# A chain between attention and experts: dummies, early ranks, a gather by tiles, and a rearranged prologue

## The diff under test

In the prologue VectorE fills the values' buffer in two halves, one before the statistics and one behind the fourth normalised tile; the epsilon of the first half of the variances is added ahead of the third tile's statistics, and the key weights are loaded apart from the query weights and ahead of them. A weighing goes by key tile and waits for the mask only at the diagonal one. The tail gets seven sets of dummy matmuls of 256 columns ("warm"), and two new uses of the banks: "spread" turns the first expert's affinities of tiles 0 to 2, which are compared and counted ahead of the last group's; the last tile's follow when its affinity is there. The gather waits for each tile's one-hot by itself. The turning of the residual's halves comes behind the first gather.

```diff
@@ -52,8 +52,11 @@
...
 FINISH_AFTER = {1: [("gates", 0)], 3: [("shift", 0)], 4: [("heads", 0)], 5: [("normed", 0)], 6: [("project", 0)],
-                8: [("centred", 0), ("heads", 1)], 9: [("route", 0), ("normed", 1)], 10: [("project", 1)]}
-TAIL = [("heads", 2), ("centred", 1), ("normed", 2), ("route", 1), ("project", 2), ("centred", 2), ("route", 2)]
+                8: [("centred", 0), ("heads", 1)], 9: [("route", 0), ("normed", 1)], 10: [("project", 1), ("warm", 0)]}
+TAIL = [("warm", 1), ("heads", 2), ("centred", 1), ("warm", 2), ("normed", 2), ("route", 1), ("warm", 3), ("project", 2),
+        ("warm", 4), ("spread", 0), ("centred", 2), ("warm", 5), ("route", 2), ("count", 0), ("warm", 6)]
+DUMMIES = (5, 2, 2, 2, 3, 2, 5)
...
@@ -285,7 +291,8 @@
...
             sp.dma_start(wmod_sb[:, 0:2 * D], wmod[:, 0:2 * D]).then_inc(in_mod, 16)
-            sp.dma_start(attn_sb[:, 0:4, :], attn_w[:, 0:4, :]).then_inc(in_qk, 16)
+            sp.dma_start(attn_sb[:, 2:4, :], attn_w[:, 2:4, :]).then_inc(in_k, 16)
+            sp.dma_start(attn_sb[:, 0:2, :], attn_w[:, 0:2, :]).then_inc(in_q, 16)
             sp.dma_start(rope_sb[:, 0, :, :], rope[:, 0, :, :]).then_inc(in_rope[0], 16)
...
@@ -464,7 +471,7 @@
...
             when_full(act, "v", 0)
-            act.wait_ge(blanks, 4)
+            act.wait_ge(blanks, 7)
             for jj in range(2):
...
@@ -556,8 +563,6 @@
...
                      x2[:, :, 0:HALF].rearrange("p (n c) d -> p c n d", n=2)).then_inc(own_ready, 1)
-            act.wait_ge(halves_turned, 1)
-            act.copy(x2_halves[:, :], bank[:, 4, 0:S // 2]).then_inc(halves_ready, 1)
             def take_gathered(e):
...
@@ -572,6 +577,8 @@
...
             take_gathered(0)
+            act.wait_ge(halves_turned, 1)
+            act.copy(x2_halves[:, :], bank[:, 4, 0:S // 2]).then_inc(halves_ready, 1)
             act.wait_ge(parts_turned, 1)
...
@@ -615,11 +622,13 @@
...
-            pe.wait_ge(in_qk, 16)
+            pe.wait_ge(in_k, 16)
             for half, columns in enumerate(HALVES):
...
                     when_free(pe, name, half)
+                    if name == "q" and half == 0:
+                        pe.wait_ge(in_q, 16)
                     pe.matmul(bank[:, bank_of(name, half), 0:S // 2], attn_sb[:, m, :], h_t[:, columns],
...
@@ -700,10 +709,13 @@
...
                     t, sets = UNITS[u]
-                    pe.wait_ge(masked, u + 1)
-                    for n, j in enumerate(sets):
-                        column = (j // 2 - pairs) * 128
-                        for kt in range(t + 1):
+                    for i in range(RT):
+                        when_read(pe, "exp", u, i)
+                    for kt in range(t + 1):
+                        if kt == t:
+                            pe.wait_ge(masked, u + 1)
+                        for n, j in enumerate(sets):
+                            column = (j // 2 - pairs) * 128
                             for i in range(RT):
...
@@ -759,7 +771,40 @@
...
                                          start=True, stop=True)
-                last.then_inc(full[k], 1)
+                elif name == "warm":
+                    for n in range(DUMMIES[g]):
+                        last = pe.matmul(bank[:, k, 0:256], ident_b[:, :], ident_b[:, :].unsqueeze(1).to_broadcast([128, 2, 128]),
+                                         start=True, stop=True)
+                        if n == 0:
+                            last.then_inc(free[k], 1)
+                elif name == "spread":
+                    pe.wait_ge(aff_ready, 2)
+                    for t in range(T - 1):
+                        last = pe.transpose(tiles_of(k)[:, t, :], affinity[:, t, 0:1].to_broadcast([128, 128]), ident[:, :])
+                elif name == "count":
+                    pe.wait_ge(consts, 4)
+                    pe.wait_ge(beats_early, 1)
+                    for j in range(T - 1):
+                        count_tile(bank[:, k, j:j + 1], 0, j)
+                if name != "count":
+                    last.then_inc(full[k], 1)
+            def count_tile(out_column, e, j):
+                for i in range(j + 1):
+                    last = pe.matmul(out_column, beats[:, e % 2, i, (j - i) * 128:(j - i + 1) * 128], ones_b[:, :],
+                                     start=(i == 0), stop=(i == j))
+                return last
+            def finish_first_ranks():
+                pe.wait_ge(aff_ready, 3)
+                pe.wait_ge(beats_early, 1)
+                pe.transpose(tiles_of(bank_of("spread", 0))[:, T - 1, :], affinity[:, T - 1, 0:1].to_broadcast([128, 128]),
+                             ident[:, :]).then_inc(aff_spread, 1)
...
@@ -822,23 +867,20 @@
...
                 pe.wait_ge(beats_ready, e + 1)
-                if e:
-                    pe.wait_ge(rank_steps, 2 * e)
+                if e >= 2:
+                    pe.wait_ge(rank_steps, 2 * e - 1)
                 for j in range(T):
-                    for i in range(j + 1):
-                        last = pe.matmul(bank[:, 1, j:j + 1],
-                                         beats[:, e % 2, i, (j - i) * 128:(j - i + 1) * 128], ones_b[:, :],
-                                         start=(i == 0), stop=(i == j))
+                    last = count_tile(bank[:, 1, j:j + 1], e, j)
                 last.then_inc(counted, 1)
...
-                pe.wait_ge(onehot_ready, e + 1)
                 if e == 0:
...
                 for t in range(T):
+                    pe.wait_ge(onehot_ready, T * e + t + 1)
                     for n in range(PARTS):
...
@@ -915,15 +957,19 @@
...
+            finish_first_ranks()
+            warm_up(WARM_UP[2], bank_of("warm", 6))
+            pe.wait_ge(beats_ready, 1)
+            count_tile(bank[:, bank_of("count", 0), T - 1:T], 0, T - 1).then_inc(full[bank_of("count", 0)], 1)
+            last_ranks = (bank_of("spread", 0), bank_of("count", 0))
             for k in range(ROTATING):
+                if k not in last_ranks:
+                    pe.wait_ge(free[k], TOTAL[k])
+            spread_affinity(1)
+            for k in last_ranks:
                 pe.wait_ge(free[k], TOTAL[k])
-            pe.wait_ge(aff_ready, 3)
-            spread_affinity(0)
+            gather(0)
             turn_halves()
-            warm_up(WARM_UP[2], 3)
-            count(0)
-            spread_affinity(1)
-            gather(0)
             for e in range(E):
...
@@ -944,11 +990,18 @@
...
             dve.memset(maxima[:, :, :], 0.0).then_inc(blanks, 1)
-            dve.memset(v_sb[:, :, :, :], 0.0).then_inc(blanks, 1)
-            dve.wait_ge(blanks, 2)
-            for jj in range(2):
-                of_heads = v_sb[:, :, :, :].rearrange("p t (h n) w -> p (t h) n w", n=2)
-                dve.memset(of_heads[:, :, jj, 16 * jj + HD:16 * jj + HD + 1], 1.0).then_inc(blanks, 1)
+            dve.memset(beaten_early[:, :], 0.0).then_inc(blank_count, 1)
+            def fill_values(half):
+                tiles = slice(half * T // 2, (half + 1) * T // 2)
+                dve.memset(v_sb[:, tiles, :, :], 0.0).then_inc(blanks, 1)
+                dve.wait_ge(blanks, 3 * half + 2)
+                for jj in range(2):
+                    of_heads = v_sb[:, tiles, :, :].rearrange("p t (h n) w -> p (t h) n w", n=2)
+                    dve.memset(of_heads[:, :, jj, 16 * jj + HD:16 * jj + HD + 1], 1.0).then_inc(blanks, 1)
+            fill_values(0)
             dve.wait_ge(in_x, 16)
...
@@ -963,28 +1016,33 @@
...
+            def normalise(t):
+                dve.wait_ge(rstd_ready, 1 + t // 2)
+                dve.tensor_scalar(xn[:, 0, t, :], x_sb[:, t, :], moments[:, 0, t, 0:1], rstd[:, 0, t:t + 1],
+                                  ALU.subtract, ALU.mult).then_inc(xn_ready, 1)
+            def take_modulation(n, k, at):
+                dve.tensor_copy(modulate[:, n, 0:1], bank[:, k, at:at + 1]).then_inc(mod_ready, 1)
+                return dve.tensor_scalar(modulate[:, n, 1:2], bank[:, k, at + 1:at + 2], 1.0, None, ALU.add)
             statistics(0)
...
             aggregate(1)
+            add_epsilon(0)
             statistics(2)
-            add_epsilon(0)
             statistics(3)
...
             add_epsilon(1)
-            def take_modulation(n, k, at):
-                dve.tensor_copy(modulate[:, n, 0:1], bank[:, k, at:at + 1]).then_inc(mod_ready, 1)
-                return dve.tensor_scalar(modulate[:, n, 1:2], bank[:, k, at + 1:at + 2], 1.0, None, ALU.add)
-            for t in range(T):
-                dve.wait_ge(rstd_ready, 1 + t // 2)
-                dve.tensor_scalar(xn[:, 0, t, :], x_sb[:, t, :], moments[:, 0, t, 0:1], rstd[:, 0, t:t + 1],
-                                  ALU.subtract, ALU.mult).then_inc(xn_ready, 1)
-                if t == 1:
-                    when_full(dve, "modulation", 0)
-                    take_modulation(0, bank_of("modulation", 0), 0).then_inc(free[bank_of("modulation", 0)], 1)
+            normalise(0)
+            normalise(1)
```

(58 more changed lines are left out.)

## What the kernel has to compute

```python
mod = (silu(c) @ wmod).reshape(4, 6, 1, -1)
sa, ca, ga, sb, cb, gb = (mod[:, i] for i in range(6))   # ga, gb: magnitude at least 0.25
h = layernorm(x) * (1 + ca) + sa
x = x + ga * attention(h, Wq, Wk, Wv, Wo)                # rope, causal softmax
h = layernorm(x) * (1 + cb) + sb
affinity = softmax(h @ gate_w.T).transpose(0, 2, 1)      # [4, 8, 512]
gating, idx = top_k(affinity, 128)
x_in = h[b, idx]
x_e = (silu(x_in @ w_gate.T) * (x_in @ w_up.T)) @ w_down.T
x = x + gb * zeros.at[b, idx].add(gating * x_e)
```

## Where the time went without the edit

| | before |
|---|---|
| median of 3 runs | 125.69 us |
| the profiled execution: its own time | 125.38 us |
| its span on the slowest core | 123.6 us |
| spans of the 8 cores | 122.3 to 123.6 us |
| mean granted TensorE clock | 0.944 to 0.953 |
| PE busy | 103.4 us (84%) |
| DVE busy | 77.8 us (63%) |
| ACT busy | 54.0 us (44%) |
| POOL busy | 33.6 us (27%) |
| chain that ended last, by engine | PE 70%, DVE 15%, issue 6%, ACT 5%, POOL 1% |

### Its profile

The page is one execution under the profiler, slowest core; times in us unless marked ns, Lnnn a source line. Parts: engine busy times, 40 slices in busy tenths (PEclk is TensorE's granted clock), DMA queues, the critical chain, the costliest instruction groups (busy, mean ns, idle before and its releaser), DMA issues.

```text
span 123.6 us, 4386 instructions; the slowest of 8 cores (122.3 to 123.6 us)
## 1 busy us (share of the span) xinstructions
PE 103.4 (84%) x1795; PEld 84.6 (68%) x1795; DVE 77.8 (63%) x265; ACT 54.0 (44%) x124; POOL 33.6 (27%) x86
## 2 busy tenths in 40 slices
PE   0389988899999789979993643899999999999971
PEld 0368768778877377766882432558988998999960
DVE  5837496749675385984615152557878879879331
ACT  4534587162755525617468224506324334333410
POOL 6320660321472202041242416400033033033210
PEclk9999999999999999999999655559999999999999
DMA  3880000165227881525000000000000000000001
GB/s 98 213 234 7 0 5 0 21 204 144 73 43 220 260 277 61 149 78 211 5 0 0 0 5 0 0 0 0 5 3 5 0 0 5 0 0 5 0 3 42
DMA packets 2611, 7.35 MB, mean 59 GB/s; under 512 B 416, under 2 KB 928, under 8 KB 2592
## 3 DMA queue, kind: packets, MB, share of 16 engines
q1 hardware_dynamic: 2448, 7.07, 19.2%
q10 hardware_dynamic: 144, 0.01, 0.1%
HBM read 6.95 MB, written 0.13 MB: 57 GB/s over the span
## 4 chain that ended last, share of the span: by engine, by line
PE 70%; DVE 15%; issue 6%; ACT 5%; POOL 1%; DVEq 0%; POOLq 0%; ACTq 0%
PE bank L653 9%; PE bank L634 8%; PE bank L709 7%; PE bank L883 6%; PE bank L871 6%; DVE maxima L1025 6%; PE bank L623 4%; PE bank L843 4%; PE bank L688 3%; PE bank L638 3%; PE bank L913 3%; PE bank L897 3%; PE bank L593 2%; ACT probs L483 2%; PE bank L829 2%
## 5 line engine op out<-in xcount | busy, mean ns | idle before, releaser
L1025 DVE TENSOR_REDUCE maxima<-bank 128x1 f32<-128x384 f32 (+3 forms) x44 | 26.0, 636 | 14.3 <-PE bank L638 14.3
L483 ACT ACTIVATE probs<-bank 128x512 f32<-128x512 f32 (+1 forms) x44 | 21.1, 563 | 15.4 <-PE bank L653 15.4
L348 POOL TENSOR_SCALAR_AFFINE_SELECT probs<-probs 128x512 f32<-128x512 f32 x16 | 9.9, 635 | 37.8 <-ACT probs L483 37.8
L653 PE MATMUL bank<-q_sets,k_kinds 32*128 32x128 f32 x320 | 15.4, 288 | 2.1 <-DVE q_sets L1034 1.1
L1139 DVE SCALAR_TENSOR_TENSOR beats<-bank,affinity,later 128x512 bf16<-128x512 f32 (+3 forms) x32 | 15.7, 546 | 1.4 <-PE bank L804 1.4
L653 PEld LDWEIGHTS bank<-q_sets,k_kinds 32*128 32x128 f32 x320 | 12.7, 185 | 4.5 <-DVE q_sets L1034 2.1
L634 PE MATMUL bank<-k_kinds,q_sets 32*128 32x256 f32 (+3 forms) x128 | 14.8, 450 | 0.3 <-issue 0.2
L709 PE MATMUL bank<-probs,v_sb 128*32 128x128 f32 x320 | 10.3, 274 | 2.2 <-POOL probs L348 2.1
L709 PEld LDWEIGHTS bank<-probs,v_sb 128*32 128x32 f32 x320 | 8.6, 110 | 2.8 <-POOL probs L348 2.2
L566 ACT ACTIVATE x_exp<-bank,modulate 128x128 f32<-128x128 f32 x8 | 3.7, 458 | 15.6 <-PE bank L843 15.6
L420 POOL CAST y_parts<-y 128x64 bf16<-128x64 f32 x7 | 1.7, 236 | 29.8 <-DVE y L1185 29.8
(11 more groups left out here) (140 smaller groups left out, 171.5 us busy)
## 6 DMA issues: line engine op xcount, KB each, us to landing
weights<-in_expert_w SPq DMA_DIRECT2D x8, 640.0 KB, 4.7
rope_sb<-in_rope SPq DMA_DIRECT2D x2, 256.0 KB, 5.6
x_sb<-in_x SPq DMA_DIRECT2D x1, 256.0 KB, 2.7
attn_sb<-in_attn_w SPq DMA_DIRECT2D x1, 256.0 KB, 5.1
wmod_sb<-in_wmod SPq DMA_DIRECT2D x1, 256.0 KB, 6.0
wmod_sb<-in_wmod SPq DMA_DIRECT2D x1, 128.0 KB, 3.5
attn_sb<-in_attn_w SPq DMA_DIRECT2D x1, 128.0 KB, 5.2
out_x<-result SPq DMA_DIRECT2D x1, 128.0 KB, 1.7
```

The costliest lines, as they stand in the source:

```text
L348: last = pool.affine_select(out=w, in_=w, compare_op=ALU.is_ge, fill=0.0, base=0, pattern=[[0, RT], [1, 128]], channel_multiplier=-1)
L483: act.activation(probs[:, u % 4, i, 0:width(u)], bank[:, bank_of("exp", u, i), 0:width(u)], ACT.Exp, scale=SCALE).then_inc(free[bank_of("e ...
L653: last = pe.matmul(at[:, slot, kt * 128:(kt + 1) * 128], k_kinds[rt, j // 2, kt * 128:(kt + 1) * 128], q_sets[rt, j, t * 128:(t + 1) * 128 ...
L1025: dve.tensor_reduce(maxima[:, u % 2, first:first + 120 * (len(sets) - 1) + 1:120], score_bank("max", u, i), AX.X, ALU.max).then_inc(free[b ...
```

## Expected

VectorE was taken to set the prologue's order, and the first expert's ranking was the largest term on the chain. 0.5 + 0.7 + 2.9 + 0.5 - 0.2 = 4.4 us off 125.7 gave 121.3 us, range 119.3 to 123.4.

## Timing with the edit

Run time went down by 3.0%.

The changed kernel takes 121.94 us (median of 4 runs, 121.30 to 123.37) against 125.75 us for the kernel before. The ratio is 0.9704 with a 95% interval of 0.9634 to 0.9775: 3% faster, and inside the forecast range. The profiled execution took 122.13 us, its slowest core 120.1 us.

The account below looks back on a forecast made before the run.

Parts of the forecast that it names:

- Half of the fill taken out ahead of the statistics: Prologue: halving VectorE's 1.76 us fill of the values before the statistics brings what follows forward; 0.5 us taken.
- The bound named: Prologue: TensorE, busy with the modulation until 5.77 us and transposing from 6.38, allows at most 0.6 us of gain.
- The weighing waits for the mask only at the diagonal tiles: Last weighing: only 8 of 32 matmuls still wait for GpSimd's mask; 0.7 us off the chain.
- The ranking, 2.9 us: First expert, affinity transposes to first gather: 5.6 us shrink to 2.7, so 2.9 us off; the largest term.
- the last count: End of the first expert's ranking: the sums and this count together were put at 0.6 us of the remaining 2.7.
- The early comparisons' charge: Ahead of the last logits: about 1.4 us of VectorE work mostly fits into its wait for TensorE; 0.2 us charged.
- The clock, 0.8 us if held: Small matmuls between 69.5 and 82.5 us: dummies holding 2.4 GHz give 0.8 us, counted as 0.5 with 6 chances in 10.
- The way to the other side: Tail: clock stays at 1.2 GHz, 21 dummies cost 4.9 us on the chain, kernel ends at about 127 us.

Follow-up runs that it names:

- the ranks late: The changed kernel with the first expert's ranking put back behind the last affinity, everything else as changed; 123.64 us, ratio 0.9818 to the kernel before.

## Afterwards

### Why the time fell by 3%, and where the prediction was right and wrong

The main cause is a shorter chain between the last affinity and the first expert's one-hot tiles, 5.07 to 3.01 us in the mean of the cores. Of those 2.06 us, 1.21 are the early ranking: with the ranking put back alone the stage took 4.22 us, and the kernel was 1.8% faster than before instead of 3.0%. The other 0.85 are, by the timelines, the turning of the residual's halves, which no longer stands ahead of the dummies and the count; no run undid that alone. The second cause is TensorE's clock, which stays low for 4.3 us around there instead of 12.8: with the narrow dummies cut to one column each, which brings 9.4 us of low clock, the mean of the cores' spans was 0.9 us longer. That kernel was still 2.1% faster than before, so most of the gain does not hang on the dummies.

With the early ranking and the halves' move as the only changes the stage took 3.22 us, the low clock lasted 12 us and reached into the first expert's gather, which gave back 0.55 us by the second expert's tokens. The cores' spans were 1.8 us shorter in the mean, but the kernel was timed only 0.5% faster (125.22 against 125.95 us): the time was 2.6 us longer than the longest span instead of 1.7. What these 0.9 us are is not shown.

By stage, the means of the spans fell by 4.3 us: 0.3 in the prologue, 0.66 in the last weighing, 0.66 from the heads to the last affinity, 2.06 from there to the one-hot tiles, 0.70 behind them, and attention's units gave nothing. The cores no longer run alike (117.5 to 120.1 us, before 122.3 to 123.6), so the slowest fell by 3.5 and the timed median by 3.8. The slowest of them spent 52.15 us in attention, 1.4 more than the mean, with 2.8 us in which TensorE stood idle and the profile shows nothing that it waited for; its clock was above the mean.

The forecast was 121.3 us, range 119.3 to 123.4; measured were 121.94. Point by point:

- Half of the fill taken out ahead of the statistics, 0.5 us: the first key projection came 0.42 us earlier than with the old prologue put back (7.55 and 7.97 us). The bound named, TensorE busy with the modulation, was not the one: VectorE waited 0.53 us for the input, and the first transposes followed the normalised tile. The timed runs do not resolve this term; the mean of the spans was 0.7 us longer with the old prologue (119.06 and 118.40 us).
- The weighing waits for the mask only at the diagonal tiles, 0.7 us: right. With the old order put back the stage took 3.07 us, with the new one 2.42. The timed runs do not resolve this term.
- The ranking, 2.9 us: the mechanism was right and the size was off. From the first late spread to the gather the slowest core took 3.18 us and not 2.7, so 2.4 came off. The sum also put down to the ranking what the halves' move brought, and did not name it. The term that was mis-sized is the last count: the sum let it follow the comparisons, but the five wide dummies stand ahead of it in TensorE's order and take 2.2 us at 1.2 GHz, longer than the four narrow comparisons (read out at 78.04 us; count at 78.54). A core at full clock took 2.47 us from the last affinity to the one-hot tile, cores at low clock up to 3.23.
- The wide dummies cannot just go: without them the one-hot tiles came 0.4 us earlier and the second expert's tokens 1.0 us later, and the kernel took 124.3 us.
- The early comparisons' charge of 0.2 us ahead of the last logits: not there. At full clock, from the residual to the last logits it took 2.50 us with the early comparisons and with the ranks late alike.
- The clock, 0.8 us if held and 0.5 as the likely value: 0.66 from the heads to the last affinity, and 6.86 against 7.65 us (0.8) on cores that held it. It fell again on 7 of 8 cores, only later and for less long. What the prediction missed is that the larger worth of the dummies lies behind that stretch, in the first gather and gate: without the narrow dummies the way to the second expert's tokens took 0.47 us more, the heads to the affinity only 0.26.
- Behind the start of the first gather nothing was expected. From the first one-hot tile on 0.7 us came, of which the sum had the way to the gather in its ranking term. Up to the second expert's tokens it is 0.17 us. The gather's first matmul follows the first tile after 0.44 us, not 0.80, and at full clock the tokens were ready 1.27 us behind the tile; before, 1.77 in the mean. The other 0.53 lie behind (35.22 instead of 35.75 us to the end). Of these, 0.21 are the gather by tiles of the last expert, whose tokens came 4.20 us after the seventh's in every kernel with that gather and 4.41 in both without it. The rest, 0.32, lies after the last tokens, where VectorE stood idle for 0.34 us only in the kernel before; its cause was not isolated.
- The way to the other side, dummies that cost 4.9 us ahead of real work at a clock that never rises, did not occur. With the narrow dummies cut to one column each the cores' spans got 0.9 us longer, not shorter.

The total came out this close in part by luck, because the misses went both ways. Up to the one-hot tiles the ranking gave 2.1 us where 2.9 stood and the prologue 0.3 for 0.5; the clock and the comparisons gave 0.4 more than their terms, and the stages behind 0.7. In the mean that is 4.3 for a forecast 4.4, of which the slowest core lost 0.8.

### What to carry to other kernels

On a chain of small matmuls between other engines' steps, price a shortened step together with the clock of what comes next: a stage that arrives earlier may arrive while TensorE is still at 1.2 GHz and give back what it gained. Dummy matmuls pay where the engine would idle, but each stands ahead of real work in its order. So compare their length at the low clock, not at the full one, with the wait they fill. In this kernel the five wide ones cost 0.4 us ahead of the one-hot tiles and saved 1.4 behind them. And once the cores no longer run alike, read all of them and more than one execution: the mean of the spans told the parts of this change apart (1.7, 0.9 and 0.7 us) where the timed ratios overlapped. The time is the longest span and something more, and that more need not stay the same.

### What the runs showed of the hardware that was not expected

- Narrow dummies did not hold the clock reliably. With TensorE busy for 1.98 and 2.29 us in two stretches of 3 us in a row the clock held on core 0 until 76.7 us and then fell. With the same code it held on core 2 through the whole stretch from 64 to 88 us, and in one execution of the kernel with the old order of the weighing on 6 of 8 cores (TensorE busy for 2.26 of 3 us there).
- The projections in the prologue took 0.77 us each at first and 0.38 later, while the granted clock of those windows reads 1.00 throughout. The length doubles as it would at half the clock; that it is the clock is not shown. All 16 of them on core 0 (shortest, median and longest in ns):

```profile
L632 PE MATMUL bank<-h_t,attn_sb x16: 379/634/767, 7.5 to 13.0; 128*128 128x256 f32 x16
```

- The same attention code took from 49.7 to 52.2 us on different cores and in different executions at full granted clock. Most of it is idle time of TensorE that ends with no releaser in the profile. The slowest core after the change has 0.86 us of it up to 43.2 us and 1.94 up to 49.9, a core with 50.02 us of attention only 0.58:

```profile
49.91 0.30 PE L697 MATMUL bank<-ident,maxima 128*32 128x128 f32 x1 [1.94 <-issue]
```

- On three cores of the traced executions the granted clock fell to 0.50 in the middle of attention, each time behind such an idle stretch, of 1.57 to 1.94 us. One of them, with no wide dummies, took 52.6 us.
